# Attention in a four-stage kernel: order of the score products' 72 rows, and the layout of the DRAM copies of Q and K

### Which function is being tuned?

```python
q = jnp.einsum('bsd,hdk->bhsk', embeddings, Wq) + bq[None, :, None, :]
k = jnp.einsum('bsd,hdk->bhsk', embeddings, Wk) + bk[None, :, None, :]
v = jnp.einsum('bsd,hdk->bhsk', embeddings, Wv) + bv[None, :, None, :]
scores = jnp.einsum('bhqk,bhsk->bhqs', q, k) / jnp.sqrt(jnp.float32(dk))
...
weights = jax.nn.softmax(scores, axis=-1)
ctx = jnp.einsum('bhqs,bhsk->bhqk', weights, v)
```

### Which lines change?

The DRAM copy of Q now has the order (batch, dimension, part, head, token), and that of K keeps (batch, part, dimension, head, token), in two tensors instead of one. The 72 rows were ordered (part of Q, part of K, dimension) and are now ordered (part of K, dimension, part of Q). A load of Q's 24 rows used to read 8 rows of DRAM three times over, by an outer dimension of three with stride zero; it now reads 24 rows, and the same 24 for each of the three loads. K's load used to repeat a block of 24 rows three times (outer dimension 3); it now repeats each of 24 rows three times (outer dimension 24). The number of DMAs, their sizes, their rows (8 KB each), the queues and all waits stay. The stores' runs in DRAM stay 1 KB long.

```diff
@@ -1504,11 +1504,10 @@
 def load_heads(sp, dram, keep, b, g, zeros):
 
     Q, K, s_ld = keep["Q"][g], keep["K"][g], keep["s_ld"][g]
-    heads = lambda x: dram["qk"][x, bass.ds(b, 1), :, :, g * GH:(g + 1) * GH, :].rearrange("b a d j t -> a (b d) (j t)")
+    rows = lambda x: dram[x][bass.ds(b, 1), :, :, g * GH:(g + 1) * GH, :].rearrange("b m n j t -> (b m n) (j t)")
     for a in range(PARTS):
-        rows = Q[a * PARTS * DK:(a + 1) * PARTS * DK].rearrange("r j t -> r (j t)")
-        sp.dma_start(rows, heads(0)[a:a + 1].broadcast_to([PARTS, DK, GH * SEQ])).then_inc(s_ld, 16)
-    src = heads(1).rearrange("a d n -> (a d) n").unsqueeze(0).broadcast_to([PARTS, PARTS * DK, GH * SEQ])
+        sp.dma_start(Q[a * PARTS * DK:(a + 1) * PARTS * DK].rearrange("r j t -> r (j t)"), rows("q")).then_inc(s_ld, 16)
+    src = rows("k").unsqueeze(1).broadcast_to([PARTS * DK, PARTS, GH * SEQ])
     sp.dma_start(K[0:ROWS].rearrange("r j t -> r (j t)"), src).then_inc(s_ld, 16)
     sp.dma_start(Q[MROW:MROW + PARTS].rearrange("r j t -> r (j t)"), zeros).then_inc(s_ld, 16)
 
@@ -1545,8 +1544,9 @@
                 for x in range(2):
                     sp.wait_ge(s_p2, i * 2 + x + 1)
                     for a in range(PARTS):
-                        rows = dram["qk"][x, i // 2, a, :, :, i % 2 * CH:(i % 2 + 1) * CH].rearrange("d h t -> h d t")
-                        sp.dma_start(rows, parts[:, i % RQ, x, a, :]).then_inc(s_d[i % RQ], 16)
+                        cols = slice(i % 2 * CH, (i % 2 + 1) * CH)
+                        rows = dram["k"][i // 2, a, :, :, cols] if x else dram["q"][i // 2, :, a, :, cols]
+                        sp.dma_start(rows.rearrange("d h t -> h d t"), parts[:, i % RQ, x, a, :]).then_inc(s_d[i % RQ], 16)
             for k in range(RQ):
                 sp.wait_ge(s_d[k], 16 * 2 * PARTS * NCH // RQ)
 
@@ -2389,7 +2389,8 @@
 def attention(nc, io, keep, slots):
 
     dram = dict(
-        qk=nc.dram_tensor("qk_parts", [2, BATCH, PARTS, DK, NH, SEQ], BF16).ap(),
+        q=nc.dram_tensor("q_parts", [BATCH, DK, PARTS, NH, SEQ], BF16).ap(),
+        k=nc.dram_tensor("k_parts", [BATCH, PARTS, DK, NH, SEQ], BF16).ap(),
         zeros=nc.dram_tensor("zero_rows", [PARTS, GH * SEQ], BF16).ap(),
         max=nc.dram_tensor("max_parts", [NG, PARTS, GH * SEQ], BF16).ap(),
     )
```

### What does the profiler show before the change?

How to read it: one execution, slowest core, us unless ns; L and a number is a source line. 1 busy time by engine, 2 the same in 40 slices (tenths; PEclk the granted TensorE clock), 3 DMA queues, 4 the chain that set the end, 5 groups by cost and what they waited for, 6 DMA issues and landing times. The chain is left out here.

```text
span 1735.5 us, 25367 instructions
## 1 busy us (share of the span) xinstructions
PE 1337.3 (77%) x7249; PEld 722.1 (42%) x7305; DVE 1246.3 (72%) x2366; ACT 874.3 (50%) x1616; POOL 920.0 (53%) x746
## 2 busy tenths in 40 slices
PE   5848887888878789999162899998998998704637
PEld 2313333333333389999140344443443343304624
DVE  6999999999997452243863988889889886352305
ACT  5746566656665635565050166655665566402310
POOL 1479899898895065516460022123643553774740
PEclk9869999999999979999685799999999999856759
DMA  1029000000000057778132111101210103032325
GB/s 54 0 94 337 5 1 0 0 0 0 0 0 0 0 147 203 222 194 226 48 111 95 50 38 47 42 30 41 72 54 31 55 28 100 11 55 73 92 86 185
DMA packets 124234, 122.66 MB, mean 71 GB/s; under 512 B 29522, under 2 KB 102463, under 8 KB 121720
## 3 DMA queue, kind: packets, MB, share of 16 engines
q1 hardware_dynamic: 102292, 97.47, 18.7%
q0 software_dynamic: 10240, 15.79, 3.1%
q10 hardware_dynamic: 11588, 8.01, 1.4%
HBM read 76.68 MB, written 50.52 MB: 73 GB/s over the span
## 5 line engine op out<-in xcount | busy, mean ns | idle before, releaser
L1964 ACT ACTIVATE t_PT<-t_ps_s 128x1024 f32<-128x1024 f32 (+3 forms) x384 | 294.3, 811 | 232.9 <-PE t_ps_s L2275 231.8
L1989 DVE TENSOR_REDUCE t_negm<-t_ps 128x1 f32<-128x512 f32 (+4 forms) x624 | 369.1, 641 | 53.1 <-PE t_ps L2256 27.3
L464 POOL TENSOR_TENSOR s_HC<-s_H,X 128x1024 f32<-128x1024 f32 x128 | 307.2, 2420 | 41.6 <-DVE s_H L585 30.0
L629 PE MATMUL ps_y<-s_HC,ident 128*128 128x512 f32 x512 | 263.7, 641 | 20.4 <-POOL s_HC L464 19.0
L2256 PE MATMUL t_ps<-heads 128*128 128x512 bf16 (+3 forms) x720 | 219.1, 341 | 59.0 <-DVE t_identb L1982 35.6
L1896 POOL TENSOR_SCALAR_AFFINE_SELECT t_PT<-t_PT 128x512 f32<-128x512 f32 x128 | 84.6, 661 | 310.7 <-ACT t_PT L1964 310.3
L2275 PE MATMUL t_ps_s<-heads 128*128 128x512 bf16 (+3 forms) x760 | 179.6, 329 | 4.8 <-ACT t_PT L1964 2.1
L2256 PEld LDWEIGHTS t_ps<-heads 128*128 128x128 bf16 x768 | 74.0, 100 | 221.5 <-DVE t_negm L1989 141.9
L2290 PE MATMUL t_ps_c<-t_PT,t_VG 128*32 128x512 f32 (+3 forms) x1536 | 164.1, 500 | 1.1 <-ACT t_CT L1926 0.6
L525 ACT ACTIVATE s_dA<-m_DT,s_A 128x512 f32 (+1 forms) x192 | 127.5, 712 | 60.8 <-DVE s_H L585 59.9
L629 PEld LDWEIGHTS ps_y<-s_HC,ident 128*128 128x128 f32 x512 | 95.0, 198 | 122.6 <-issue 68.9
(11 more groups left out here) (326 smaller groups left out, 2371.5 us busy)
## 6 DMA issues: line engine op xcount, KB each, us to landing
f_w<-in_W_dram SPq DMA_DIRECT2D x93, 256.0 KB, 5.2
y_Y<-token_expert_rows SPq DMA_DIRECT2D x8, 1024.0 KB, 11.2
token_expert_rows<-X SPq DMA_DIRECT2D x42, 192.0 KB, 2.6
heads<-qk_parts SPq DMA_DIRECT2D x42, 192.0 KB
heads<-qk_parts SPq DMA_DIRECT2D x14, 576.0 KB
qk_parts<-p_parts SPq DMA_DIRECT2D x48, 128.0 KB, 3.0
expert_rows<-X SPq DMA_DIRECT2D x27, 192.0 KB, 2.4
f_XS<-expert_rows SPq DMA_DIRECT2D x19, 256.0 KB
```

The costliest lines, as they stand in the source:

```text
L464: nc.gpsimd.tensor_tensor(HC[:, g % RING], H[:, g % RING], row_wide(C_sb[:, g % RING, :], 2), ALU.mult).then_inc(s_hc, 2)
L629: nc.tensor.matmul(ps_y[c][:], ident[:], HC[:, g % RING, c, :], start=g == 0, stop=g == N - 1, skip_group_check=True).then_inc(s_y, 1)
L1964: nc.scalar.activation(PT[:, n % RP, 2 * p:2 * p + 2, 0:wd], src, ACT.Exp, scale=DK ** -0.5).then_inc(s_exp, 1)
L1989: nc.vector.tensor_reduce(out, ps_1[use % BANKS1][:, 0:h * width].rearrange("p (h k) -> p h k", h=h), AX.X, ALU.max, negate=True).then_inc ...
```

### What were the times without the change?

| | |
|---|---|
| median of three runs | 1732.72 us (1729.69 to 1733.56) |
| profiled execution, its own time | 1737.35 us |
| profiled execution, span | 1735.5 us |
| TensorE busy | 1337.3 us (77%) |
| VectorE busy | 1246.3 us (72%) |
| ScalarE busy | 874.3 us (50%) |
| GpSimd busy | 920.0 us (53%) |
| mean over the span of what the DMA engines moved | 71 GB/s |

### What happened to the run time?

New time over old: 0.9877, so faster.

The changed kernel takes 1711.05 us (median of four runs, 1710.73 to 1714.55) against 1733.14 us (four runs). The ratio is 0.9877, with a 95% interval of 0.9854 to 0.99: faster by 1.2%, or 17 to 25 us. The forecast was 1711 us.

What follows compares the result with a forecast made beforehand. It took the projection's end to be held by stores queued behind head loads; then SyncE's issues (29 us from 881.9), 3 us landing and 3 us sharing end it near 917 instead of 938.66, 22 us earlier: 1711 us, range 1704 to 1721.

Steps and rivals of the forecast that it cites:

- each load to run on three engines: Head loads during the projection: an outer dimension of three was read as 3 of 16 DMA engines, 0.19 share, 79 GB/s.
- twelve from 24 outer rows: Head loads after the change: with 24 rows on both sides, twelve engines were expected to share each load.
- the pace of SyncE's issues: End of the projection: 48 stores at 0.61 us, 29 us from 881.9, so 911 before landing and sharing.
- 3 us for sharing with the loads: End of the projection: some 3 us added because stores share engines with head loads; stage ends near 917.
- nothing from the attention stage: Behind the projection: nothing should move, TensorE busy 91 of 100 us; perhaps a microsecond from shorter idle at lower clock.
- a group of loads was to take 4 us on twelve engines: Head loads within the projection: 4 us a group of 1.18 MB instead of 15, about 7 us for two.
- 21.6 forecast: Projection's end: the stage was to end near 917 instead of 938.66 us, given as 22 us earlier.

### Why was the prediction right?

The main cause: before, each of Q's and K's head loads ran on 3 of the 16 DMA engines, and two groups of them were issued in the middle of the projection, whose stores need the same engines too. The stores piled up behind the loads: one took 24.9 us to land, SyncE's queue was held while it issued them (50.1 us for the 48 issues together), and the projection lasted 56.7 us from its first store. With 12 engines a load the issues take 29.8 us and the projection 36.9, and the kernel takes 1711.05 us instead of 1733.14. With only those two groups back on three engines it took 1731.71 us; with only the other fourteen, 1710.45. With all loads on three engines, but the two groups moved behind the projection, it took 1727.47 us: even loads issued some 20 us later cost less than loads in the way of the stores.

- The prediction took each load to run on three engines because of the outer dimension of three in its source, and expected twelve from 24 outer rows. This was read off one window, a DMA share of 0.19 at 79 GB/s. It held. With the order of the loads changed and the DRAM layout left alone the kernel took 1716.81 us, with the new layout and the old order 1731.3. The counts of DMA packets under 512 bytes, 576 more after the change, fit 3, 8 and 12 engines exactly. The row order of the contraction and the layout are only the way to a source with 24 outer rows.
- It expected the stores then to go at the pace of SyncE's issues: 48 at 0.61 us from the first at 881.9 us, so 911, plus 3 us to land, plus 3 us for sharing with the loads, or 35.1 us in all. This held nearly. With no loads in their way the stage lasted 33.6 us, with the DMA engines 0.75 busy; with the loads it lasts 36.9 us, so sharing costs 3.3 us. The pace itself was taken a little short: with nothing in their way the stores follow each other every 0.65 us, since some 0.05 us passes between two issues of 0.60.
- It expected nothing from the attention stage, and this held. From the first score product to the end, the eight profiled kernels took 789.5 to 794.0 us, with no order by the loads' engines. SyncE waited there 147.6 us for the stores of maxima with the fourteen late loads on three engines and 31.5 us with them on twelve, at the same time of the kernel (1710.45 and 1711.05 us).
- One term was mis-sized: a group of loads was to take 4 us on twelve engines, by four times the rate of three. In a stretch with little but loads the rate rose from 79 to 173 GB/s, 2.2 times, so by that rate the 1.18 MB of a group take 6.8 us. It did little harm, since the loads overlap with stores whose pace the issues set. It did show, at least in part, when the two early groups were issued on twelve engines at the start of the next stage: the first score product then came 11.2 us after that start, where 6 to 8 were expected.
- The match to 0.05 us is luck. The projection itself gave 19.8 us (56.7 less 36.9), against 21.6 forecast. In the profiled pair the first store comes 4.2 us earlier after the change (881.94 and 877.74), in a part with the same work, and the rest is 2.7 us shorter. Over all eight profiled kernels that first store lies between 877.7 and 884.3 us; the two kernels with 12 engines in all early loads within the projection have the two earliest, 877.7 and 878.5. Whether that is chance or has to do with the program was not tried.

### What carries over to other kernels?

Read a DMA window with nothing else in flight: a share of 0.19 is 3 of 16 engines, and it points to a source whose outer dimension is a small broadcast. Put the broadcast inside and the rows outside, and choose the order of a contraction's rows so that this can be done; the layout in DRAM need change only where it adds outer rows. What such a load costs is not its own time but that of whatever shares its engines and is waited for, here stores that end a stage, and the queue that issues them: look for issues far longer than their median (6.7 us against 0.61 here). The same loads far ahead of their use cost nothing that can be told from noise on three engines or on twelve.

### What did the runs show of the hardware?

The rate grew less than the number of engines: head loads moved 79 GB/s on three engines (26 an engine) and 173 to 177 on twelve (14 to 15 an engine), with a busy share that answers to about 3 and 12 engines (0.19, and 0.76 to 0.79). Over 922 to 928 us of the kernel without early loads it was 194 GB/s, or 16 an engine. What holds twelve back was not tried. With stores in flight as well, the DMA engines moved up to 316 GB/s in a window of 5 us (895 to 900 us of the changed kernel), so it isn't a limit on the whole.

The issuing queue was held back too: with the two early groups on three engines single stores took up to 6.7 us to issue on SyncE's queue, though those loads had been issued from ScalarE's; with no loads in the way none took more than 0.69 us.

The issue of Q's load by SyncE took 696 ns (median) with an outer broadcast of three and 362 ns with 24 plain rows on both sides; K's took 687 ns with the outer dimension of three and 784 with 24.
